# Column attention on Trainium2: scores over four column tiles in turn, averages in four row tiles and eight banks

## The edit

The scores' two loops change places, so that four consecutive matmuls go to four column tiles. The averages use the turned probabilities as they are (`probT`, one copy per quarter instead of four): each pair has a matmul of its own on 32 rows, with 128 moving columns instead of 256, four row tiles in turn, each into a bank of its own; from `j` = 2 on, even and odd `j` use different banks. ScalarE copies pairs 0 and 1 of each `j`, VectorE pairs 2 and 3. The order of the softmax on VectorE and of the work at the end of the scores changes with it, and averages from `j` = 2 on wait for all four quarters of `probT`. GpSimd no longer clears `pbd`.

```diff
+    def average_bank(self, j, i):
+
+        return i if j >= 2 and j % 2 == 0 else 4 + i
...
         def scores(q, j):
             wait(pe, self.masked, q - 1)
-            for i in range(4):
-                pair = QUARTER_PAIRS * q + 4 * j + i
-                for c in range(KC):
+            for c in range(KC):
+                for i in range(4):
+                    pair = QUARTER_PAIRS * q + 4 * j + i
                     mm = pe.matmul(bank[i * PAIR_KEYS:(i + 1) * PAIR_KEYS, q % 2, j * P:(j + 1) * P],
...
         def average(j):
+            pe.wait_ge(self.probT_done, 2 if j < 2 else QUARTERS)
             if j % 2 == 0:
-                pe.wait_ge(self.pbd_front_done, j // 2 + 1)
-                pe.wait_ge(self.pbd_back_done, j // 2 + 1)
                 stream.ready(pe, self.rows[j // 2])
-            for c in (2, 3, 0, 1):
-                for r in range(2):
-                    b, rows = 4 + 2 * (c // 2) + r, slice(64 * r, 64 * (r + 1))
-                    if c % 2 == 0:
-                        wait(pe, self.u_back_done if c == 2 else self.u_front_done, 2 * (j - 1) + r + 1)
-                    col = j % 2 * DM + c * P
-                    mm = pe.matmul(bank[:, b, c % 2 * 2 * P:(c % 2 + 1) * 2 * P], stream.columns(self.rows[j // 2], col, col + P)[rows],
-                                   self.pbd[rows, j].rearrange("p i n -> p (i n)"), start=True, stop=True,
-                                   skip_group_check=True, tile_position=(64 * r, 0))
-                    if c % 2 == 1:
-                        mm.then_inc(self.averaged[b], 1)
+            if j == 2:
+                pe.wait_ge(self.shifted, QUARTERS)
+            else:
+                read = 1 if j == 1 else j - 1
+                wait(pe, self.u_front_done, 2 * read if j > 0 else 0)
+                wait(pe, self.u_back_done, 2 * read if j > 0 else 0)
+            for c in range(KC):
+                for i in range(4):
+                    rows, col = slice(i * PAIR_KEYS, (i + 1) * PAIR_KEYS), j % 2 * DM + c * P
+                    mm = pe.matmul(bank[:, self.average_bank(j, i), c * P:(c + 1) * P],
+                                   stream.columns(self.rows[j // 2], col, col + P)[rows], self.probT[rows, j, :],
+                                   start=c == 0, stop=c == KC - 1, skip_group_check=True, tile_position=(i * PAIR_KEYS, 0))
+                    if c == KC - 1:
+                        mm.then_inc(self.averaged[i], 1)
...
+        turn_scores(3)
+        average(0)
         turn_probs(2)
-        average(0)
-        turn_scores(3)
-        for j in range(1, 4):
-            average(j)
+        average(1)
         turn_probs(3)
-        for j in range(4, JS):
+        for j in range(2, JS):
             average(j)
         pe.wait_ge(self.x_loaded, 16)
+        pe.wait_ge(self.u_back_done, 2 * (JS - 1))
...
+    def turned_probs(self, q):
+        return self.probT[:, 2 * q:2 * q + 2, :], self.core.bank[:, self.prob_bank(q), 0:2 * P].rearrange("p (j n) -> p j n", j=2)
+
+    def averages(self, j, i):
+
+        to = self.u[:, :, :, 16 * j + 4 * i:16 * j + 4 * (i + 1)]
+        return to, self.core.bank[:, self.average_bank(j, i), :].rearrange("p (c n h) -> p c h n", c=KC, h=HEADS)
...
-        act.wait_ge(self.zeroed, 1)
-        for q in range(3):
+        exponent(0)
+        for q in range(1, QUARTERS):
             exponent(q)
-            read_probs(q)
+            if q < 3:
+                read_probs(q - 1)
         read_averages(0)
-        exponent(3)
-        for j in range(1, 4):
-            read_averages(j)
+        read_probs(2)
+        read_averages(1)
         read_probs(3)
-        for j in range(4, JS):
+        for j in range(2, JS):
             read_averages(j)
...
-        row_totals(0)
-        mask_scores(1)
-        shift(1)
-        read_probs(0)
...
-        for j in range(4, JS):
+        for q in range(1, QUARTERS):
+            mask_scores(q)
+            row_totals(q - 1)
+            shift(q)
+        row_totals(QUARTERS - 1)
+        for j in range(JS):
             read_averages(j)
...
-        nc.gpsimd.memset(self.pbd[:], 0.0).then_inc(self.zeroed, 1)
```

More of the change, by code:

```diff
@@ L279, in __init__ @@
         self.oT_hi, self.oT_lo = [sb(n, [P, 2, QPG, P], F32R) for n in ("oT_hi", "oT_lo")]
-        self.pbd = sb("pbd", [P, JS, 2, P])
+        self.probT = sb("probT", [P, JS, P])
         with ExitStack() as early:
@@ L287, in __init__ @@
                  "qk_even_done", "qk_odd_done", "scores_done", "masked", "scores_turned", "top_done", "shifted", "exp_done",
-                 "total_done", "inv_done", "prob_ready", "zeroed", "prob_turned", "pbd_front_done", "pbd_back_done",
+                 "total_done", "inv_done", "prob_ready", "prob_turned", "probT_done",
                  "u_front_done", "u_back_done", "o_done", "o_hi_done", "o_lo_done", "out_done")
@@ L291, in __init__ @@
          self.qk_even_done, self.qk_odd_done, self.scores_done, self.masked, self.scores_turned, self.top_done, self.shifted, self.exp_done,
-         self.total_done, self.inv_done, self.prob_ready, self.zeroed, self.prob_turned, self.pbd_front_done, self.pbd_back_done,
+         self.total_done, self.inv_done, self.prob_ready, self.prob_turned, self.probT_done,
          self.u_front_done, self.u_back_done, self.o_done, self.o_hi_done, self.o_lo_done, self.out_done) = map(sem, names)
-        self.averaged = {b: sem(f"averaged{b}") for b in (4, 5, 6, 7)}
+        self.averaged = [sem(f"averaged{i}") for i in range(4)]
         block = core.stream.block
@@ L301, in __init__ @@
             self.wq[g] = [first, block(BLOCK, (self.q_done, g + 1))]
-        self.rows = [block(BLOCK, (self.averaged[5], 2 * (i + 1))) for i in range(JS // 2)]
+        self.rows = [block(BLOCK, (self.averaged[3], 2 * (i + 1))) for i in range(JS // 2)]
         self.wv, self.wo = [], {}
@@ L399, in values @@
                 stream.ready(pe, self.wv[g // 2])
+            if g == 0:
+                pe.wait_ge(self.u_back_done, 2 * JS)
+                pe.wait_ge(self.u_front_done, 2 * JS)
             for n, k in enumerate((2, 3, 0, 1)):
-                if g == 0 and k % 2 == 0:
-                    pe.wait_ge(self.u_back_done if k == 2 else self.u_front_done, 2 * JS)
                 col = g % 2 * DM + k * P
@@ L503, in read_probs @@
             act.wait_ge(self.prob_turned, q + 1)
-            nc.scalar.copy(*self.diagonal(q, 0))
-            nc.scalar.copy(*self.diagonal(q, 1)).then_inc(self.pbd_front_done, 1)
+            nc.scalar.copy(*self.turned_probs(q)).then_inc(self.probT_done, 1)
         def read_averages(j):
-            for r in range(2):
-                act.wait_ge(self.averaged[4 + r], j + 1)
-                nc.scalar.copy(*self.averages(j, 0, r)).then_inc(self.u_front_done, 1)
-        act.wait_ge(self.zeroed, 1)
-        for q in range(3):
+            for i in (0, 1):
+                act.wait_ge(self.averaged[i], j + 1)
+                nc.scalar.copy(*self.averages(j, i)).then_inc(self.u_front_done, 1)
+        exponent(0)
+        for q in range(1, QUARTERS):
             exponent(q)
-            read_probs(q)
+            if q < 3:
+                read_probs(q - 1)
         read_averages(0)
-        exponent(3)
-        for j in range(1, 4):
-            read_averages(j)
+        read_probs(2)
+        read_averages(1)
         read_probs(3)
-        for j in range(4, JS):
+        for j in range(2, JS):
             read_averages(j)
@@ L571, in row_totals @@
             nc.vector.reciprocal(self.inv[:, q], self.total[:, q]).then_inc(self.inv_done, 1)
[L573 to L576, removed]
         def read_averages(j):
-            for r in range(2):
-                dve.wait_ge(self.averaged[6 + r], j + 1)
-                nc.vector.tensor_copy(*self.averages(j, 2, r)).then_inc(self.u_back_done, 1)
+            for i in (2, 3):
+                dve.wait_ge(self.averaged[i], j + 1)
+                nc.vector.tensor_copy(*self.averages(j, i)).then_inc(self.u_back_done, 1)
         dve.wait_ge(self.mask_loaded, 16)
-        dve.wait_ge(self.zeroed, 1)
         mask_scores(0)
         shift(0)
-        row_totals(0)
-        mask_scores(1)
-        shift(1)
-        read_probs(0)
[L591 to L604, removed]
-        for j in range(4, JS):
+        for q in range(1, QUARTERS):
[4 more added lines that the diff above has]
+        for j in range(JS):
             read_averages(j)
```

## What the kernel has to compute

```python
S, B, H = tokens.shape                     # 16, 64, 512
qkv = jnp.einsum('sbh,ph->sbp', tokens, weight_qkv)
...
k = jnp.repeat(k, Q_PER_GROUP, axis=2)
v = jnp.repeat(v, Q_PER_GROUP, axis=2)
...
scores = jnp.einsum('bhsd,bhtd->bhst', q, k) * scale
scores = jnp.where(causal, scores, jnp.finfo(scores.dtype).min)
attn = jax.nn.softmax(scores, axis=-1)
out = jnp.einsum('bhst,bhtd->bhsd', attn, v)
out = out.transpose(2, 0, 1, 3).reshape(S, B, NUM_HEADS * HEAD_DIM)
return jnp.einsum('sbe,he->sbh', out, weight_proj)
```

## Baseline

| | before |
|---|---|
| three runs, us | 391.47, 395.86, 413.71 (median 395.86) |
| the profiled execution, us | 393.36 |
| its span on the slowest core, us | 391.0 (8 cores: 386.9 to 391.0) |
| TensorE busy | 372.2 us (95%) |
| TensorE weight load busy | 290.0 us (74%) |
| VectorE, ScalarE, GpSimd busy | 205.3, 143.4, 43.1 us |
| granted TensorE clock, by core | 0.992 to 0.998 |
| scores, L356 | 256 records, 17.3 us busy |
| averages, L390 | 128 records, 17.3 us busy |

### Profiler output for the unedited kernel

The page is one execution under the profiler, slowest core; times in us unless marked ns, Lnnn a source line. Parts: engine busy times, 40 slices in busy tenths (PEclk is TensorE's granted clock), DMA queues, the critical chain, the costliest instruction groups (busy, mean ns, idle before and its releaser), DMA issues. The chain is left out here.

```text
span 391.0 us, 6321 instructions; the slowest of 8 cores (386.9 to 391.0 us)
## 1 busy us (share of the span) xinstructions
PE 372.2 (95%) x2592; PEld 290.0 (74%) x2592; DVE 205.3 (53%) x383; ACT 143.4 (37%) x246; POOL 43.1 (11%) x44
## 2 busy tenths in 40 slices
PE   8699999999999999999999989999999999999984
PEld 8589997977565658986667968888887887544552
DVE  0142533567755444278153577766665380755663
ACT  1142332135543524255413144344434633513540
POOL 2000000100000001124210132222202130100000
PEclk9999999999999999999999999999999999999998
DMA  7999996003343577960045999898799810598800
GB/s 190 305 340 316 305 322 230 4 1 109 107 163 91 180 265 215 279 219 2 2 162 169 216 340 274 236 269 264 240 259 244 308 39 0 188 299 266 255 13 27
DMA packets 23531, 75.37 MB, mean 193 GB/s; under 512 B 4416, under 2 KB 4928, under 8 KB 23248
## 3 DMA queue, kind: packets, MB, share of 16 engines
q1 hardware_dynamic: 23360, 74.72, 61.1%
q10 hardware_dynamic: 144, 0.26, 0.3%
HBM read 74.71 MB, written 0.26 MB: 192 GB/s over the span
## 5 line engine op out<-in xcount | busy, mean ns | idle before, releaser
L106 DVE TENSOR_TENSOR w_lo<-w_raw,w_hi 128x1024 fp32r<-128x1024 f32 x45 | 55.5, 1264 | 17.2 <-ACT w_hi L101 17.2
L101 ACT CAST w_hi<-w_raw 128x1024 fp32r<-128x1024 f32 x45 | 45.5, 1045 | 12.2 <-DMA w_raw<-in_weights_dram 11.9
L155 PE MATMUL banks<-w_raw,xT 128*128 128x512 f32 (+2 forms) x96 | 38.8, 553 | 0.1
L338 PE MATMUL banks<-xT,w_raw 128*128 128x128 f32 x256 | 30.3, 276 | 4.0 <-DMA w_raw<-in_weights_dram 3.7
L338 PEld LDWEIGHTS banks<-xT,w_raw 128*128 128x128 f32 x256 | 29.7, 192 | 5.2 <-DMA w_raw<-in_weights_dram 4.1
L162 PEld LDWEIGHTS banks<-still 128*128 128x128 f32 x234 | 30.0, 207 | 4.2 <-issue 3.0
L162 PE MATMUL banks<-still 128*128 128x128 f32 x234 | 31.4, 293 | 1.1 <-DVE still L534 1.1
L1051 PE MATMUL banks<-xT,w_raw 128*128 128x128 f32 x256 | 30.7, 278 | 1.4 <-DVE l1a_by_sin L1184 1.4
L155 PEld LDWEIGHTS banks<-w_raw,xT 128*128 128x128 f32 x96 | 17.3, 190 | 18.6 <-issue 17.5
L1051 PEld LDWEIGHTS banks<-xT,w_raw 128*128 128x128 f32 x256 | 29.3, 192 | 2.0 <-DVE l1a_by_sin L1184 1.5
L404 PE MATMUL banks<-l0a_u,w_raw 128*128 128x512 f32 x64 | 28.6, 592 | 0.0
(11 more groups left out here) (209 smaller groups left out, 660.1 us busy)
## 6 DMA issues: line engine op xcount, KB each, us to landing
w_raw<-in_weights_dram SPq DMA_DIRECT2D x128, 512.0 KB, 7.4
f_b<-in_f_b_dram SPq DMA_DIRECT2D x2, 1152.0 KB, 14.3
l0a_xkT<-in_xkT_dram SPq DMA_DIRECT2D x4, 512.0 KB, 13.2
w_raw<-in_weights_dram SPq DMA_DIRECT2D x3, 256.0 KB, 10.1
x_bo<-in_x_bo_dram SPq DMA_DIRECT2D x2, 256.0 KB, 8.2
xT<-in_xqT_dram ACTq DMA_DIRECT2D x1, 256.0 KB, 7.0
x<-in_x_rows_dram SPq DMA_DIRECT2D x1, 256.0 KB, 14.8
ctx_raw<-in_ctxT_dram SPq DMA_DIRECT2D x1, 256.0 KB, 14.1
```

The lines of the kernel that those rows point to most:

```text
L101: self.nc.scalar.copy(self.w_hi[:, m % SPLIT_SLOTS, 0:w], self.raw[:, n % RAW_SLOTS, 0:w]).then_inc(self.hi_done, 1)
L106: dve.tensor_tensor(self.w_lo[:, m % SPLIT_SLOTS, 0:w], self.raw[:, n % RAW_SLOTS, 0:w], self.w_hi[:, m % SPLIT_SLOTS, 0:w].bitcast(F32), ...
L155: mm = pe.matmul(out, x[:, k, :], self.stream.columns(blocks[k // per_block], col, col + n), start=start and k == 0, stop=stop and k == KC ...
L338: mm = pe.matmul(bank[:, g % 2, h * P:(h + 1) * P], stream.columns(n, col, col + HD), core.xT[:, k, :], start=k == 0 and h == 0, stop=k == ...
```

## On the chip

Run time went down by 2.4%.

The changed kernel took 383.33 us (median of 4 executions, 382.77 to 383.67) against 394.39 us before (median of 4 executions, 391.47 to 413.71). The ratio is 0.9756, 95% interval 0.9716 to 0.9796: faster by 2.4%, or 9.6 us (from 392.93 us).

What follows compares the result with a forecast made beforehand. The prediction took TensorE to set the pace from the first score to the values, with later stages waiting on it. Scores 4.5 us plus averages 1.5 us made 6 us, from 394 us to 388 us, range 383.5 to 394 us.

Steps and rivals of the forecast that it cites:

- 4.5 us from the scores: Score matmuls: mixing column tiles saves 5.8 us, of which the softmax chain takes back about 1.3 us; 4.5 us gained.
- 1.5 us from the averages: Averages: six rounds save some 4 us, the wait for the last quarter's softmax takes 2.5 us back; 1.5 us gained.
- The mechanism of the scores: Score matmuls: mixing column tiles, as cross attention does, should shorten the interval between records, 67.7 ns before.
- 45 ns a record: Score matmuls: estimated interval with mixed tiles instead of 67.7 ns; 256 x 23 ns, or 5.8 us less.
- What the softmax takes back: Scores: the softmax chain of a quarter, mask to last turn, takes back about 1.3 us of the 5.8 us saved.
- A round (one `j`): Averages: eight banks let TensorE and the reader overlap, about 1.45 us instead of 2.1 us, bound by VectorE.
- The case for a slower kernel: Averages: doubled weight loads keep 100 ns, 3.2 us a round; 395 us, or 402 us with fallen clock; over 2% slower 0.08.
- six rounds save 4 us: Averages: overlap through eight banks, at about 1.45 us a round, saves some 4 us over 6 rounds.
- the wait before the third: Averages: rounds from the third wait for the last quarter's softmax, some 7 us after the last mask; 2.5 us back.
- the sum: Whole kernel: 4.5 us from scores plus 1.5 us from averages, 6 us gained, from a usual 394 us to 388 us.

## Review

### Why the prediction was right in its direction and too small in its size

The forecast was 388 us from a usual 394 us, a gain of 6 us (4.5 us from the scores, 1.5 us from the averages), in a range of 383.5 to 394 us, with a chance of 0.65 on a change within 2% and 0.27 on a larger gain. Measured were 383.33 us, 0.2 us below the range, and a gain of 9.6 us (ratio 0.9756, interval 0.9716 to 0.9796): just beyond 2%, the less likely of the two. The mechanism of the scores was right, its size was not.

**Main cause.** The gain comes from the order of the score matmuls. In a row to one 128x32 column tile, the weight loads of the records start every 62.7 ns; with four column tiles in turn they start every 25.1 ns, and 64 records take 1.96 us instead of 4.33 us. The scores fell from about 18.4 to about 10.5 us on every core. With this exchange of loops alone in the old kernel the mean undisturbed core (one whose clock is not lowered over the whole execution) went from 387.9 to 382.9 us; with the new averages alone it went to 385.5 us; with both, to 379.0 us. That the order is the cause is shown. Whether it works through the tile or through the place in PSUM to which consecutive matmuls add, which the order changes too, stays open.

**The step that failed: 45 ns a record.** The forecast read from cross attention that alternated tiles issue a record of 256 moving columns every 62 ns, and took 45 ns for records of 128, which had 67.7 ns each (4.33 us for 64). That is 23 ns saved per record, 5.8 us in all. The runs showed 25.1 ns: less than half of 62 ns, not three quarters. Cross attention alternates two column tiles; with two column tiles in turn the scores took 33.5 ns for half the columns, so the row of 62 ns should have been about halved, and four tiles brought another 8 ns. By the rows of 64 records (4.33 us before, 1.96 us after), 9.5 us went, not 5.8 us. This term alone is 3.7 us too small, and the whole forecast was 3.6 us too small.

The Trainium skill ("TensorE: Matmul & The Clock Gate", Part 3: Packing small matmuls — row/col tiling, Measured speedup vs the span model) gives 3.07 times for four row tiles and 2.38 times for three column tiles, both with 512 moving columns. The trace agrees in kind: from one column tile to four the starts came 62.7 / 25.1 = 2.5 times as often, with 128 moving columns.

**What the softmax takes back: 1.3 us forecast, 1.6 us by subtraction.** The scores' stretch shrank by 7.9 us and not by 9.5 us. Waits in it that the trace shows are 0.9 us, 0.56 us of them for GpSimd's normalisation. The size was right; that all of it is the softmax is not shown.

**The averages: 1.5 us forecast, 1.9 us measured** from first average to first value (the averages changed alone shortened the whole stage by 2.3 us). A round (one `j`) was forecast at 1.45 us instead of 2.1 us, bound by VectorE, and took 1.33 us at full clock, VectorE's ten copies of five rounds standing without a gap in 6.65 us. The third round started 7.3 us after the start of the last mask, as forecast (about 7 us). The case for a slower kernel, weight loads of 128 columns that keep 100 ns each, did not come: 32 took 1.01 us. The eight banks are what the averages rest on: with four, and TensorE at full clock by spare matmuls, a round took 2.70 us, longer than the 2.1 us of before with its 64-row tiles.

That 1.5 us came so close is in part luck. The forecast had six rounds save 4 us and the wait before the third take 2.5 us back. From the start of the third round to the first value the kernel before took 14.5 us, the changed kernel 10.7 us on its slowest core and, with the waits filled so that the clock stayed up, 9.2 us; the third round began 4.3, 6.5 and 6.0 us after the first. So at full clock the rounds save 5.3 us and the wait takes back 1.7 us: 3.6 us gained, and the fallen clock, which the sum did not hold, takes half of it.

The Trainium skill ("TensorEngine Tiling (Array Packing)", PSUM Bottleneck) says that after tiling the copies out of PSUM may become the limit; here they did at full clock, with 1.29 us of VectorE's copies to 1.01 us of weight loads in a round.

**What the sum left out: the clock.** A fallen clock stood only in the forecast's case for a slower kernel. It did fall: on the changed kernel's slowest core TensorE waited 1.89 us before the second round of averages, for a bank that VectorE copied out only behind the last quarter's softmax; the granted clock was half (1.2 GHz) from about 77 to 84 us, and three rounds took 1.7 us each. With 11 spare matmuls in the two waits the clock stayed at full and first score to first value fell from 28.5 to 26.8 us. So 1.7 us of what the change could bring were lost there, and 0.7 us more in the mean behind the first value (2.5 us on the slowest core, 1.6 us of them in records that a second fall of the clock made longer; it came on two of the eight cores). In the kernel before, TensorE's longest idle time between the first score and the first value was 0.65 us, and its clock was 1.00 throughout.

The Trainium skill ("TensorE: Matmul & The Clock Gate", A second HAM failure mode: psum-queue depth-cycling) tells of a kernel whose small idle times between groups of matmuls, as it cycles through banks, bring the clock down again. With the averages in four banks this case shows something like it, though the waits are for the copies out of the same four banks and the clock stays down instead of going to and fro: granted clock 0.50 from 80 to 100 us, rounds of 3.60 us, and 39.8 us from first score to first value, which was 35.3 us when spare matmuls filled the same waits.

### What to carry to other kernels

Small matmuls on tiles of the array belong in turns over the tiles, not in runs on one; take the interval from a row with the same number of tiles and of moving columns. Where only another number of columns is at hand, scaling came near here (62 ns for 256 columns on two tiles, 33.5 ns for 128). Narrower, faster matmuls need banks enough that the copies out don't hold them, since a wait on a reader can be paid twice: once as a wait and once by a clock that falls (waits of 1.5 us in each round with four banks; those of about 0.3 us in the kernel before left the clock at 1.00). Where a faster stage opens a wait behind it, look at the granted clock in windows of a microsecond, and fill the wait or move work into it.

### What the runs showed of the hardware that was not expected

- Two column tiles in turn gave 33.5 ns a record and four gave 25.1 ns, so most of the gain comes with the second tile. One tile alone took a record of 128 moving columns every 62.7 ns.
- Weight loads of 32 rows by 128 columns, on four row tiles in turn (25.5 ns apart, from 0.98 us for 32 of which one lasts 0.19 us), came as fast as those of 128 rows by 32 columns (25.1 ns).
- 11.6 us separate the changed kernel from one that differs only in the number of banks for the averages and the waits that go with it: this one was 2.7 us slower than the kernel before the change, in spite of scores that were 8 us shorter.
- The same program with the same wait of 1.34 us before the same 32 records had its granted clock fall on two cores of eight in one execution (5.36 us on one of them, 3.81 us where the clock stayed at 1.00).
